# Expert stage in 39 units of 256 rows from a table made on the chip, with results scattered to token rows

**Trace summary.** The page is one execution under the profiler, slowest core; times in us unless marked ns, Lnnn a source line. Parts: engine busy times, 40 slices in busy tenths (PEclk is TensorE's granted clock), DMA queues, the critical chain, the costliest instruction groups (busy, mean ns, idle before and its releaser), DMA issues.

```text
span 1503.0 us, 18705 instructions
## 1 busy us (share of the span) xinstructions
PE 1202.3 (80%) x6584; PEld 864.5 (58%) x6584; DVE 1102.1 (73%) x1494; ACT 802.0 (53%) x1130; POOL 841.2 (56%) x556
## 2 busy tenths in 40 slices
PE   4677888977969779787787559999366988899888
PEld 2254565755646567565566437777255666676555
DVE  2499999999999999999998211111246896977882
ACT  2657685775856858657564123333134545545442
POOL 1488888997989989889798221010475430200000
PEclk9799998998979989899886669999755999999999
DMA  4545424243251352423422122332110000000000
GB/s 145 201 173 195 163 113 173 92 172 147 97 195 64 121 201 90 183 110 119 172 90 86 42 65 92 96 103 78 42 39 25 20 24 15 15 8 15 15 15 22
DMA packets 61695, 143.92 MB, mean 96 GB/s; under 512 B 7719, under 2 KB 42935, under 8 KB 49318
## 3 DMA queue, kind: packets, MB, share of 16 engines
q1 hardware_dynamic: 55590, 128.84, 24.2%
q0 software_dynamic: 6016, 13.94, 2.8%
HBM read 122.01 MB, written 21.50 MB: 95 GB/s over the span
## 4 chain that ended last, share of the span: by engine, by line
PE 29%; DVE 11%; POOL 6%; issue 5%; ACT 2%; DMA 1%; POOLq 0%; DVEq 0%; ACTq 0%
PE pE L1450 6%; PE pH L1441 6%; PE pO L1515 3%; PE pD L1562 2%; POOL gx L681 2%; PE pG L1547 2%; DVE hs L991 2%; POOL dB L621 2%; DVE pv L1241 1%; ACT xnB L919 1%; PE pD L1558 1%; DVE stB L1171 1%; PE pP L1530 1%; PE pY L1292 1%; PE pU L1552 1%
## 5 line engine op out<-in xcount | busy, mean ns | idle before, releaser
L621 POOL TENSOR_TENSOR dB<-wu,brep 128x1024 f32<-128x1024 f32 x256 | 598.7, 2375 | 33.8 <-DVE hs L991 32.8
L991 DVE TENSOR_TENSOR_SCAN hs<-dA,dB 128x1024 f32<-128x1024 f32 x256 | 567.9, 2269 | 24.5 <-POOL dB L621 7.6
L740 ACT ACTIVATE dA<-dl,A 128x1022 f32<-128x1022 f32 x256 | 284.9, 1115 | 157.7 <-DVE hs L991 156.4
L1292 PE MATMUL pY<-ident,hs 128*128 128x128 f32 x2048 | 283.4, 290 | 60.3 <-DVE yzT L1052 33.3
L1292 PEld LDWEIGHTS pY<-ident,hs 128*128 128x128 f32 x2048 | 252.3, 151 | 107.4 <-DVE yzT L1052 41.0
L704 POOL TENSOR_TENSOR rsB<-veB,halfs 128x4 f32<-128x4 f32 x16 | 16.2, 1013 | 250.3 <-DVE nmB L1179 250.3
L1356 PE MATMUL pJ<-xnT,w_tap 128*128 128x512 f32 x256 | 117.8, 603 | 6.6 <-ACT zs L819 2.7
L870 ACT ACTIVATE he<-pH,b 128x512 f32<-128x512 f32 x96 | 65.9, 687 | 106.6 <-PE pH L1441 105.5
L669 POOL DMA_DIRECT2D slots_out<-ye x24 | 18.1, 756 | 172.1 <-DVE ye L1150 163.9
L656 POOL DMA_INDIRECT slots_in<-xn,sidx x64 | 64.2, 1002 | 69.4 <-DVE gwt L1121 55.3
L1441 PE MATMUL pH<-xeT,w 128*128 128x512 f32 x192 | 89.3, 609 | 1.6 <-DVE xeT L1144 1.6
(11 more groups left out here) (183 smaller groups left out, 1926.7 us busy)
## 6 DMA issues: line engine op xcount, KB each, us to landing
brep<-b_rows SPq DMA_DIRECT2D x96, 1024.0 KB, 4.8
slots_in<-xn SPq DMA_DIRECT2D x12, 512.0 KB, 9.5
xe<-slots_in SPq DMA_DIRECT2D x24, 256.0 KB, 3.2
slots_out<-ye POOLq DMA_DIRECT2D x24, 256.0 KB, 2.5
xres<-in_L_attn_x_dram SPq DMA_DIRECT2D x8, 512.0 KB, 4.1
w<-in_L_ffn_w_dram SPq DMA_DIRECT2D x16, 256.0 KB, 3.0
out_dram<-xres SPq DMA_DIRECT2D x16, 256.0 KB, 2.3
slots_in<-xn,sidx POOLq DMA_INDIRECT x64
```

Source lines behind the costliest of these rows:

```text
L621: pool.tensor_tensor(dB[i % NM][:, :], wu[g.par][:, h, :], brep[n // 2 % NR][:, n % 2, :], ALU.mult).then_inc(m_mul, 1)
L740: act.activation(dA[i % NA][:, :, 1:L], dl[g.par][:, h, :].rearrange("p (b t) -> p b t", b=SEQ)[:, :, 1:L], ACT.Exp, scale=A[:, N * h + n: ...
L991: dve.tensor_tensor_scan(hs[i % NB][:, :], dA[i % NA][:, :, :].rearrange("p b t -> p (b t)"), dB[i % NM][:, :], 0.0, ALU.mult, ALU.add).th ...
L1292: last = pe.matmul(pY[:, k, :], hs[i % NB][:, k * 128:(k + 1) * 128], ident[:, :], is_transpose=True, start=(i % N == 0 and k % 4 == 0), s ...
```

**Starting point.**

| what | value |
|---|---|
| time, median of 3 runs | 1501.91 us (1500.97 to 1502.63) |
| the profiled execution's own time | 1504.82 us |
| its span | 1503.0 us |
| mean granted TensorE clock | 0.888 of full speed |
| busy: PE, DVE, ACT, POOL | 1202.3, 1102.1, 802.0, 841.2 us |
| expert stage, first transpose to last addition | 880.3 to 1065.2 us |
| from 1000 to 1050 us: PE busy, granted clock, data moved | 50.00 of 50 us, 1.00, 93 GB/s |
| from 1080 to 1100 us: the same | 7.50 of 20 us, 0.50, 30 GB/s |

**Task.**

```python
x = x + ssm(norm(x))          # conv, selective scan of 16 states, 256 inner channels
x = x + experts(norm(x))      # the stage that the change is in
x = x + attention(norm(x))    # 16 heads, per sequence position
x = x + gated_ffn(norm(x))    # 384 hidden

def experts(x, router_w, w1, b1, w2, b2):        # E = 8, N = 8192 tokens, D = 128, F = 512
    C = ceil(1.5 * N / E)                         # 1536 slots for each expert
    probs = softmax(x @ router_w.T)
    chosen_e, chosen_p = argmax(probs), max(probs)
    pos = (number of earlier tokens of the same expert)
    kept = pos < C
    buf = zeros((E, C, D)).at[chosen_e, clip(pos, 0, C - 1)].add(x * kept)
    h = gelu(einsum('ecd,edf->ecf', buf, w1) + b1)
    eo = einsum('ecf,efd->ecd', h, w2) + b2
    return eo[chosen_e, clip(pos, 0, C - 1)] * (chosen_p * kept)
```

**Patch.** A unit is now 256 rows of one expert. There are 39 units, (8192 + 8 x 255) / 256, which is the most that any split of the tokens can need. After the last group is counted, VectorE works out in 12 steps, for each unit, the first slot and the expert; SyncE reads both into registers and issues the loads. Every unit loads its expert's weights and biases, which lie in DRAM as one block, into one of four buffers. Each row in `slots_in` has a 129th element with its token's number, and empty slots hold 8192, which a scatter skips. Two GpSimd scatters for each unit write the results to the tokens' rows in `tok_out`, cleared beforehand by 8 more transfers, and the last stage's 64 gathers become 16 loads of SyncE in token order.

```diff
+        RW = D + 1
+        slots_in = nc.dram_tensor("slots_in", (SLOTS, RW), fp32, kind="Internal").ap()
+        tok_out = nc.dram_tensor("tok_out", (TOK, D), fp32, kind="Internal").ap()
...
+        UR = 256
+        UNITS = (TOK + E * (UR - 1)) // UR
+        RING = 4
...
-        ZC = SLOTS * D // 128 // (KT * D)
+        ZC = SLOTS // (128 * KT)
+        ZT = TOK // (128 * KT)
...
         here[0] = ExitStack()
-        w1 = [sb(f"w1{i}", [128, FF]) for i in range(2)]
-        w2 = [sb(f"w2{i}", [128, KF, D]) for i in range(2)]
-        b1 = [sb(f"b1{i}", [128, KF]) for i in range(2)]
-        b2 = [sb(f"b2{i}", [128, D]) for i in range(2)]
-        xe = [sb(f"xe{i}", [128, 4, D]) for i in range(2)]
-        xeT = [sb(f"xeT{i}", [128, 512]) for i in range(2)]
-        he = [sb(f"he{i}", [128, KF, 512]) for i in range(2)]
-        ye = [sb(f"ye{i}", [128, 4, D]) for i in range(2)]
-        pT = [pb(f"pT{i}", [128, 512]) for i in range(2)]
-        pH = [pb(f"pH{i}", [128, 512]) for i in range(KF)]
-        pE = [pb(f"pE{i}", [128, 512]) for i in range(2)]
+        KU = UR // 128
+        W2, B1, B2 = FF, FF + KF * D, FF + KF * D + KF
+        we = [sb(f"we{i}", [128, B2 + D]) for i in range(RING)]
+        w1 = [we[i][:, 0:FF] for i in range(RING)]
+        w2 = [we[i][:, W2:B1].rearrange("p (k d) -> p k d", k=KF) for i in range(RING)]
+        b1 = [we[i][:, B1:B2] for i in range(RING)]
+        b2 = [we[i][:, B2:B2 + D] for i in range(RING)]
+        xe = [sb(f"xe{i}", [128, KU, RW]) for i in range(RING)]
+        tok = [sb(f"tok{i}", [128, KU], i32) for i in range(RING)]
+        xeT = [sb(f"xeT{i}", [128, UR]) for i in range(2)]
+        he = [sb(f"he{i}", [128, KF, UR]) for i in range(2)]
...
         def run_units(eng, unit, last):
-            body = 2 * UE
-            for k in range(body):
+            first = 2 * RING
+            times = (UNITS - first) // RING
+            for k in range(first):
                 unit(Group(k))
-            with eng.Fori(0, UNITS // body - 2) as i:
-                for k in range(body):
-                    unit(Group(body + k, i, body))
-            for k in range(UNITS - body, UNITS):
+            with eng.Fori(0, times) as i:
+                for k in range(RING):
+                    unit(Group(first + k, i, RING))
+            for k in range(first + RING * times, UNITS):
                 unit(Group(k))
             last(Group(UNITS))
...
-                    sp.dma_start(slots_in[k * (SLOTS // ZC):(k + 1) * (SLOTS // ZC), :].rearrange("(p r) d -> p (r d)", p=128),
-                                 zero).then_inc(s_zero, 16)
+                    if k < ZC:
+                        sp.dma_start(slots_in[k * 128 * KT:(k + 1) * 128 * KT, :].rearrange("(p r) d -> p (r d)", p=128),
+                                     zero).then_inc(s_zero, 16)
+                    else:
+                        sp.dma_start(tok_out[(k - ZC) * 128 * KT:(k - ZC + 1) * 128 * KT, :].rearrange("(p r) d -> p r d", p=128),
+                                     xn2[:, :, 0:D]).then_inc(s_zero, 16)
                 if kind == "late":
                     load_states(q, NR + k, 1)
                 if kind == "back":
...
                     load_states(q, k, 0)
-            AHEAD.update({n: 0 for n in "late0 late1 late2 late3 back0 back1 back2 back3".split() + [f"zero{k}" for k in range(ZC)]})
+            AHEAD.update({n: 0 for n in "late0 late1 late2 late3 back0 back1 back2 back3".split() + [f"zero{k}" for k in range(ZC + ZT)]})
             AHEAD.update({n: 1 for n in "rows0 next0 next1 next2 next3".split()})
-            SP_SIDE = {0: "zero0", 1: "late0", 2: "zero1", 3: "late1", 4: "zero2", 5: "late2", 6: "zero3", 7: "late3", 8: "zero4", 10: "zero5",
-                       12: "zero6", 14: "zero7", 16: "zero8", 17: "back0", 18: "zero9", 19: "back1", 20: "zero10", 21: "back2", 22: "zero11",
-                       23: "back3", 24: "rows0", 25: "next0", 27: "next1", 29: "next2", 31: "next3"}
+            SP_SIDE = {0: "zero0", 1: "late0 zero12", 2: "zero1", 3: "late1 zero13", 4: "zero2", 5: "late2 zero14", 6: "zero3", 7: "late3 zero15",
+                       8: "zero4", 9: "zero16", 10: "zero5", 11: "zero17", 12: "zero6", 13: "zero18", 14: "zero7", 15: "zero19", 16: "zero8",
+                       17: "back0", 18: "zero9", 19: "back1", 20: "zero10", 21: "back2", 22: "zero11", 23: "back3", 24: "rows0", 25: "next0",
+                       27: "next1", 29: "next2", 31: "next3"}
             run_groups(sp, None, side, SP_SIDE, start="rows0 next0 next1 next2 next3")
...
             sp.wait_ge(m_sum, G * NS)
-            def weights(e):
-                par = e.par
-                if e.least(2):
-                    sp.wait_ge(e_add, (e - 1) * UE)
-                one = lambda n: P[n][bass.ds(e * 1, 1)]
-                sp.dma_start(w1[par][:, :], one("L0_ffn_w1").rearrange("a d f -> d (a f)")).then_inc(s_we[par], 16)
-                sp.dma_start(w2[par][:, :, :], one("L0_ffn_w2").rearrange("a (k p) d -> p (a k) d", p=128)).then_inc(s_we[par], 16)
-                sp.dma_start(b1[par][:, :], one("b1T").rearrange("a p k -> p (a k)")).then_inc(s_we[par], 16)
-                sp.dma_start(b2[par][:, :], one("L0_ffn_b2").to_broadcast([128, D])).then_inc(s_we[par], 16)
-            def load(t):
-                if t.least(2):
-                    sp.wait_ge(e_T, (t - 2) * 1 + 1)
-                sp.dma_start(xe[t.par][:, :, :], slots_in[bass.ds(t * 512, 512), :].rearrange("(k p) d -> p k d", p=128)
-                             ).then_inc(s_xe[t.par], 16)
-            def unit(t):
-                load(t)
-                if t.off % UE == 2 and (t.reg is not None or t.off < UNITS - UE):
-                    weights(t // UE + 1)
-            weights(Group(0))
+            def weights(t):
+                if t >= RING:
+                    sp.wait_ge(e_add, t - RING + 1)
+                e = sp.value_load(unit_tab[0:1, UNITS + t:UNITS + t + 1], min_val=0, max_val=E - 1)
+                sp.dma_start(we[t % RING][:, :], P["experts"][bass.ds(e, 1)].rearrange("a p f -> p (a f)")).then_inc(s_we[t % RING], 16)
+            def rows(t):
+                at = sp.value_load(unit_tab[0:1, t:t + 1], min_val=0, max_val=SLOTS - UR)
+                sp.dma_start(xe[t % RING][:, :, :], slots_in[bass.ds(at, UR), :].rearrange("(k p) d -> p k d", p=128)
+                             ).then_inc(s_xe[t % RING], 16)
+            sp.wait_ge(s_unit, UNIT_STEPS)
+            for t in range(RING):
+                weights(t)
+            sp.wait_ge(s_scat, 16 * TILES)
+            for t in range(RING):
+                rows(t)
             load_w3 = [(wq, "w_qT"), (wo, "w_outT"), (wkr, "wkr"), (mask8, "mask8"), (gi, "w_gateT"), (ui, "w_upT")]
             for dst, name in load_w3:
                 sp.dma_start(dst[:, :], P[name]).then_inc(s_w3, 16)
             sp.dma_start(di[:, :, :], P["w_downT"].rearrange("(k p) d -> p k d", p=128)).then_inc(s_w3, 16)
-            sp.wait_ge(s_scat, 16 * TILES)
-            run_units(sp, unit, lambda t: None)
+            for t in range(RING, UNITS):
+                weights(t)
+                rows(t)
+            for i in range(RING):
+                sp.wait_ge(s_ye[i], 16 * KU * len(range(i, UNITS, RING)))
+            def token_rows(j):
+                for i in range(B // BQ):
+                    if j >= 1:
+                        sp.wait_ge(A_DVE.sem, A_DVE.upto(j - 1, f"x2_{i}"))
+                    sp.dma_start(gx[:, BQ * i:BQ * i + BQ, :],
+                                 tok_out.rearrange("(l j p) d -> p l j d", j=TB, p=128)[:, BQ * i:BQ * i + BQ, j, :]).then_inc(s_gx[i], 16)
+            for j in range(TB - 1):
+                token_rows(j)
             for t in range(TU):
                 j, c = t // BQ, t % BQ
                 sp.wait_ge(X_ACT.sem, X_ACT.upto(t, "x4"))
                 sp.dma_start(P["out"][BQ * c:BQ * c + BQ, 128 * j:128 * j + 128, :].rearrange("b p d -> p b d"), tiles_of(t)).then_inc(s_out, 16)
+                if t == 0:
+                    token_rows(TB - 1)
             sp.wait_ge(s_out, 16 * TU)
...
                 pool.memset(xnT[i][:, :, 0:PAD], 0.0)
             pool.iota(w8[:, :], pattern=[[-1, E]], base=E, channel_multiplier=0,
                       allow_small_or_imprecise_dtypes=True).then_inc(s_cst, 1)
-            pool.memset(zero, 0.0).then_inc(s_zr, 1)
-            pool.wait_ge(s_cst, 1)
+            pool.iota(tokb[:, :], pattern=[[128, KT]], base=0, channel_multiplier=1,
+                      allow_small_or_imprecise_dtypes=True)
+            pool.iota(tokq[:, :], pattern=[[GT, G]], base=0, channel_multiplier=0,
+                      allow_small_or_imprecise_dtypes=True)
+            pool.iota(fill[:, :], pattern=[[UR, CAP // UR]], base=0, channel_multiplier=0,
+                      allow_small_or_imprecise_dtypes=True)
+            pool.iota(unum[:, :], pattern=[[1, UNITS]], base=0, channel_multiplier=0,
```

(181 more changed lines are left out.)

**Estimate beforehand.** The prediction took TensorE to bound the kernel in the expert stage, with gathers and issue time leading the seam behind it. Its terms summed as 1502 - 19 - 30 + 4 = 1457 us, range 1430 to 1483.

**Effect.** Run time went down by 2.5%.

| what | before | after |
|---|---|---|
| time, median | 1501.74 us | 1462.27 us (1461.07 to 1469.96) |
| ratio, 95% interval | | 0.9748 (0.9728 to 0.9769) |
| span of the profiled execution | 1503.0 us | 1460.5 us |
| first transpose of the expert stage | 880.3 us | 881.0 us |
| last addition of the expert stage, its end | 1065.2 us | 1047.5 us |

The account below looks back on a forecast made before the run.

Parts of the forecast that it names:

- TensorE bounds the expert stage, so fewer rows are less time: Expert stage: 512 rows take 7.44 us, 256 rows half, 3.72 us; 39 units take 145 us, 33 us less at best.
- A unit takes 4.1 us, 19 us off: Expert stage: 835 KB per unit need 3.9 us at 213 KB per us; estimated 4.1 us a unit, 160 us in all.
- the late row loads: Expert stage: rows of unit t are asked for only after unit t-4 leaves PSUM, behind two register loads and the weights.
- Scatters fit on GpSimd: Expert stage: a unit's two scatters take GpSimd 2 x 1.3 us, so they fit within the unit's time.
- The gathers go, 30 us off: Seam before the last stage: gathers and issue time, about 59 us of the chain, go; work they partly hid leaves 30 us.
- 4 us given back by the table, the constants, the clearing and weights no longer loaded ahead: Table, longer constants before the scan, twenty instead of twelve clearing transfers and weights not loaded ahead cost about 4 us.
- The way to end slower, register loads that hold a unit near 6 us: Expert stage: register loads and late row loads make it 234 us, 55 us more, kernel about 1531 us; chance of slower 0.05.

**Why the prediction was right, and where it was not.**

The forecast was 1457 us in a range of 1430 to 1483, with 19 us off in the expert stage, 30 us off between it and the last stage, and 4 us given back. The time was 1462.27 us. The main causes of the 39 us are two, each shown by a run. The expert stage runs 39 units of 256 rows in 166.5 us where the kernel before took 184.9 us for 24 units of 512; with such 24 units put back, and the scatters and loads in order kept, the stage took 184.4 us and the kernel 1479.4. And GpSimd's 64 gathers, one every 1.3 us, no longer lead the start of the last stage: with the gathers alone put back, last addition to end went from 413.0 to 438.7 us, where the kernel before had 437.8.

- *TensorE bounds the expert stage, so fewer rows are less time.* Right as far as it goes. Half the rows take half the time (1.73 and 1.80 us in place of 3.44 and 3.57), and with nothing in the way a unit takes 3.74 us, as a kernel showed that asks for a unit's rows ahead of its weights.
- *A unit takes 4.1 us, 19 us off.* The size held (a row load every 4.15 us, 18.4 us off), the reason half. The forecast leaned on traffic, 835 KB for each unit at 213 KB per us, and named the late row loads beside it. The traffic was not the limit: with rows asked for ahead of weights, the same bytes went in 3.74 us a unit for most of the stage, which took 152.9 us in place of 166.5, and the kernel took 1445.5 us. The limit was a loop of waits over two units. The addition of unit t-4 takes 0.4 us; 1.84 us later, behind two register loads and the weights, SyncE issues the load of the rows of unit t; they need 3.3 us to land; then come 0.44 us of transposes and 1.8 us of the second product of unit t-2, down(t-2). Together that is about 8 us. It spans two units and not four, although there are four buffers, because TensorE works in order and down(t-2) stands behind the transposes of unit t. The weights ahead of the rows also slow their landing: 3.1 to 4.8 us on the chain of waits, as against a median of 2.4 with the rows first.
- *Scatters fit on GpSimd.* Right: two every unit, 1.27 us apart, and GpSimd then waited for VectorE.
- *The gathers go, 30 us off.* The mechanism was right and the term was too large: 24.8 us. When the fourth group of rows was added, 13.8 us had come off: the first rows were added 8.2 us after the last addition, where the gathers had needed 10.7, and the next three groups followed every 2.6 us as fast as VectorE took them, where they had come 5.3 to 7.0 us apart. From there to the first matmul of the attention's output projection only 5.5 us more came off, since behind the rows stood a ladder of ScalarE copies and matmuls at half clock that the gathers had hidden. Keeping TensorE busy through the gap raised the granted clock from 0.50 to 0.83 there and shortened the way from the first rows to that projection by 3.2 us, so the clock is a part of the missing 5 us; the ladder itself was read and not tested. The last 5.4 us came off behind that projection. That part took 353.4 and 354.2 us in the two kernels with gathers and 343.9 to 349.3 us in the four without, and the granted clock differed too (0.96 over the last 250 us with gathers, 0.97 to 1.00 without), so how much of this is the gathers' stays open. The Trainium skill, "TensorE: Matmul & The Clock Gate", Part 1, says that the array runs at 1.2 GHz after idleness and at 2.4 GHz when kept busy; the trace agrees, with 0.50 behind the idle stretch and 1.00 in the stretch with the added matmuls.
- *4 us given back by the table, the constants, the clearing and weights no longer loaded ahead.* Near in size: the first transposes came only 0.7 us later, but the last group's routing had ended 2.5 us sooner (its last step started at 863.2 us, before at 865.6), and from that step to the first transposes it took 17.8 us in place of 14.7. Most of these 3.1 us are the last scatter of rows, which landed after 4.88 us in place of 2.18 with four weight loads in flight; in the kernel with 24 fixed units, whose first weights were asked for at 830.9 us, it landed after 2.21 us and the way took 15.0 us. The table's 12 steps ran from 863.2 to 866.5 us beside the scatters and cost nothing to be seen. The routing ended between 862.5 and 866.2 us in the six kernels, so its 2.5 us are no gain of the change that could be shown.
- *The way to end slower, register loads that hold a unit near 6 us.* It did not come: a register load took SyncE 0.27 us and the address arithmetic 0.15 us.

**What to carry to other kernels.**

When units are made smaller, count the waits as a loop: from the step that frees a buffer, through issue, landing and the in-order queue of the engine that needs it, back to that step. The number of units that the loop spans may be set by the order of work on the engine, not by the number of buffers; what the next step needs first should then be asked for first, which here took 13.6 us off the stage for a change of the order alone. And when a chain is led by 64 small issues of one engine, look at what they hide before taking their whole share as the gain.

**What the runs showed of the hardware.**

The time of identical code in the last stage varied with TensorE's granted clock. From the first output projection to the end the changed kernel took 348.8 us and the kernel with rows ahead of weights 344.1 us. Windows of their last two parts, first of the changed kernel, then of the other:

```profile
1210.00:1300.00 90.00, 79.62 (x477) 57.77 (x478) 75.60 (x171) 48.08 (x87) 12.24 (x16) 0.98 0.03 10
1300.00:1460.00 160.00, 139.45 (x766) 95.79 (x764) 112.72 (x197) 69.58 (x119) 8.44 (x14) 0.97 0.06 17
```

```profile
1198.00:1288.00 90.00, 79.35 (x480) 57.24 (x481) 77.05 (x174) 49.58 (x90) 12.22 (x16) 1.00 0.04 12
1288.00:1443.00 155.00, 135.30 (x763) 93.58 (x761) 110.97 (x195) 67.81 (x115) 8.43 (x14) 0.99 0.06 16
```

A granted clock of 0.97 to 0.98 as against 0.99 to 1.00 goes with the 4.7 us. Differences below about 5 us between the totals of single profiled executions are therefore no evidence for a change. The runs of one kernel spread by as much or more: the changed kernel took 1461.07 to 1469.96 us, and seven runs of the kernel before 1501.01 us (mean granted clock 0.901) to 1505.97 us (0.890).
